# Attention scores with both sides' projections in one bank and 384-column matmuls, and x loaded transposed, in a four-layer graph network

### What does this kernel compute?

```python
for l in range(2):                       # layers 0 and 1
    m_left = einsum('bsh,oh->bso', h, W_left[l])
    m_right = einsum('bsh,oh->bso', h, W_right[l])
    u_left = einsum('bih,bjh->bij', h, m_left) / temper
    u_right = einsum('bih,bjh->bij', h, m_right) / temper
    u = u_left * adj_tri + u_left * diag_mask + u_right * swapaxes(adj_tri, 1, 2)
    delta_exp_u = exp(u) * adj
    attention = delta_exp_u / (sum(delta_exp_u, axis=2, keepdims=True) + 1e-10)
    h_lin = einsum('bsh,oh->bso', h, W_lin[l]) + b_lin[l]
    h = relu(_layer_norm(matmul(attention, h_lin), ln_a[l], ln_b[l]))
x = _layernorm(x + h)
for l in range(2):                       # layers 2 and 3
    u = einsum('bid,bjd->bij', h, h) / temper
    ...                                  # softmax, upper, diagonal and lower part with weights of their own
x = _layernorm(x + h)
```

### What was edited?

The weights of both sides are now laid out so that the projection is made on the query's side, h W, and each of the three project banks holds one block of 128 features as [right | left], 256 columns each. For row block r the scores are then one product of the features (stationary) with 384 neighbouring columns of these banks: for r = 0 the columns are right of block 0 and of block 1, then left of block 0; the operands change places. Each row block gets its own bank, and VectorE picks the side of the diagonal block within that bank. The other side's stage, its copy by ScalarE and its add by VectorE are gone. x is loaded a second time, transposed, and is split from there; the six transposes of turn/in are gone, and the row-wise x is used only for the residual.

```diff
     "pe": """
-        turn/in/0 context/3/1 project/0/0/0 project/0/0/1 project/0/0/2 value/0/0/0 score_other_side/0/0
-        turn/in/1 score/0/0 value/0/0/1 project/0/1/0 project/0/1/1 context/0/0 project/0/1/2 value/0/1/0
-        score_other_side/0/1 turn/0/0 score/0/1 value/0/1/1 project/1/0/0 project/1/0/1 context/0/1
-        project/1/0/2 value/1/0/0 score_other_side/1/0 turn/0/1 score/1/0 value/1/0/1 project/1/1/0
-        project/1/1/1 context/1/0 project/1/1/2 value/1/1/0 score_other_side/1/1 score/1/1 turn/1/0 value/1/1/1
+        turn/in/0 context/3/1 project/0/0/0 project/0/0/1 project/0/0/2 value/0/0/0 score/0/0/0
+        turn/in/1 score/0/0/1 value/0/0/1 project/0/1/0 project/0/1/1 context/0/0 project/0/1/2 value/0/1/0
+        score/0/1/0 turn/0/0 score/0/1/1 value/0/1/1 project/1/0/0 project/1/0/1 context/0/1
+        project/1/0/2 value/1/0/0 score/1/0/0 turn/0/1 score/1/0/1 value/1/0/1 project/1/1/0
+        project/1/1/1 context/1/0 project/1/1/2 value/1/1/0 score/1/1/0 score/1/1/1 turn/1/0 value/1/1/1
...
     "dve": """
         turn/in/0 finish/3/0 merge/3/1 project/0/0/0 project/0/0/1 project/0/0/2 value/0/0/0
-        score_other_side/0/0 norm/3/1 turn/in/1 score/0/0 resid/3/1 attend/0/0 value/0/0/1 stats/3/1
+        score/0/0/0 norm/3/1 turn/in/1 score/0/0/1 resid/3/1 attend/0/0 value/0/0/1 stats/3/1
         project/0/1/0 project/0/1/1 context/0/0 project/0/1/2 finish/3/1 norm/0/0 value/0/1/0
-        score_other_side/0/1 turn/0/0 score/0/1 attend/0/1 value/0/1/1 project/1/0/0 project/1/0/1 context/0/1
-        project/1/0/2 norm/0/1 value/1/0/0 score_other_side/1/0 turn/0/1 score/1/0 attend/1/0 value/1/0/1
+        score/0/1/0 turn/0/0 score/0/1/1 attend/0/1 value/0/1/1 project/1/0/0 project/1/0/1 context/0/1
+        project/1/0/2 norm/0/1 value/1/0/0 score/1/0/0 turn/0/1 score/1/0/1 attend/1/0 value/1/0/1
         project/1/1/0 project/1/1/1 context/1/0 norm/1/0 resid/1/0 project/1/1/2 stats/1/0 value/1/1/0
-        score_other_side/1/1 finish/1/0 score/1/1 turn/1/0 value/1/1/1 attend/1/1 score/2/0 context/1/1 norm/1/1
+        score/1/1/0 finish/1/0 score/1/1/1 turn/1/0 value/1/1/1 attend/1/1 score/2/0 context/1/1 norm/1/1
         mask/2/0 resid/1/1 value_right/2/0/0 value_left/2/0/0 value_left/2/0/1 turn_probs/2/0 value_right/2/0/1
...
             with sp.Fori(1, PAIRS) as i:
+                for s in per:
+                    sp.wait_ge(xT_split[s], i)
+                    load_xT(s, i)
                 for s in per:
                     sp.wait_ge(resid_used[s], i)
...
             def featured(i, item):
 
                 _, l, s, _ = item
-                pe.wait_ge(turn_free, i * TURN_N + TURN_AT[(TURN, l - 1, s, 0)] + 1)
+                if l == 0:
+                    pe.wait_ge(xT_split[s], i + 1)
+                else:
+                    pe.wait_ge(turn_free, i * TURN_N + TURN_AT[(TURN, l - 1, s, 0)] + 1)
 
             def featured_hi(i, item, k):
 
@@ -383,9 +397,9 @@
                 featured(i, item)
                 out = bank(i, item)
                 for half in range(2):
-                    side, o = divmod(2 * g + half, KC)
+                    side = 1 - half
                     last = product(out[:, half * S:(half + 1) * S],
-                                   [weight(3 * l + side, k, tile(o)) + features(s, k, slice(0, S)) for k in range(KC)])
+                                   [weight(3 * l + side, k, tile(g)) + features(s, k, slice(0, S)) for k in range(KC)])
                 last.then_inc(gemm_filled, 1)
...
-            def projected(side, k, r):
-                at = slice((side * KC + k) * S + r * P, (side * KC + k) * S + (r + 1) * P)
+            def projected(k, r):
+                at = slice(k * BANK + r * P, k * BANK + (r + ROWS + 1) * P)
                 return proj[:, 0, at], proj[:, 1, at]
 
-            def score_other_side(i, item):
-
-                _, l, s, _ = item
+            def score_attention(i, item):
+
+                _, l, s, r = item
                 out = bank(i, item)
-                for r in range(ROWS):
-
-                    both, high = out[:, 2 * r * P:(2 * r + 2) * P], out[:, 2 * r * P:(2 * r + 1) * P]
-
-                    pe.wait_ge(hi_done, i * HI_N + HI_AT[(PROJECT, l, s, 1 + r)] + 1)
-                    for k in range(KC):
-                        nc.tensor.matmul(both, projected(r, k, r)[0], hT[s][:, :, k, tile(r)], start=(k == 0), stop=False)
-                    for g in range(2) if r == 0 else (2,):
+
+                def part(k):
+                    pe.wait_ge(hi_done, i * HI_N + HI_AT[(PROJECT, l, s, k)] + 1)
+
+                def split():
+                    for g in range(KC):
                         released(pe, i, (PROJECT, l, s, g))
-                    for k in range(KC):
-                        last = nc.tensor.matmul(high, projected(r, k, r)[1], hT[s][:, 0, k, tile(r)],
-                                                start=False, stop=(k == KC - 1))
-                last.then_inc(gemm_filled, 1)
-
-            def score_attention(i, item):
-
-                _, l, s, _ = item
-                out = bank(i, item)
-                for r in range(ROWS):
-                    last = product(out[:, r * S:(r + 1) * S],
-                                   [projected(1 - r, k, r) + features(s, k, slice(0, S)) for k in range(KC)])
-                last.then_inc(gemm_filled, 1)
+                waits = ((1,), split, part) if r == 0 else ()
+                product(out[:, 0:(ROWS + 1) * P], [features(s, k, tile(r)) + projected(k, r) for k in range(KC)], *waits)\
+                    .then_inc(gemm_filled, 1)
...
+                if l == -1:
+                    act.wait_ge(xT_loaded[s], 16 * (i + 1))
+                    nc.scalar.copy(hi, xT_in[s][:, :]).then_inc(xT_hi[s], 1)
+                    return
...
-                    elif stage == OTHER:
-                        nc.scalar.copy(other_side[:, :, :], halves(product_of(now, item))[:, :, 0, :])\
-                          .then_inc(other_copied, 1)
                     elif stage == ATTEND:
-                        released(act, now, (SCORE, l, s, 0))
+                        for r in range(ROWS):
+                            released(act, now, (SCORE, l, s, r))
                         flat = scores[:, :, :].rearrange("p r j -> p (r j)")
...
-                if plain(l):
+                if l == -1:
+                    dve.wait_ge(xT_hi[s], i + 1)
+                    vec.tensor_tensor(lo, xT_in[s][:, :], hi, ALU.subtract).then_inc(xT_split[s], 1)
...
-            def add_other_side(i, item):
-
+            def score_attention(i, item):
+
+                _, l, s, r = item
                 k = GEMM_AT[item]
-                dve.wait_ge(other_copied, i * 4 + nth(item) + 1)
-                vec.tensor_tensor(other_side[:, :, :], halves(gemm_ps[k % GEMM_BANKS])[:, :, 1, :],
-                                  other_side[:, :, :], ALU.add)\
-                   .then_inc(gemm_free[k % GEMM_BANKS], 1)
-
-            def score_attention(i, item):
-
-                _, l, s, _ = item
-                k = GEMM_AT[item]
-                before = (OTHER, l, s, 0)
                 own = gemm_ps[k % GEMM_BANKS]
                 dve.wait_ge(gemm_filled, i * GEMM_N + k + 1)
-                released(dve, i, before)
                 apart(dve)
-                diag = own[:, :].rearrange("p (a j) -> p a j", j=P)[:, 0:4:3, :]
-                step(vec.copy_predicated(diag, take_side[:, :, :], other_side[:, :, :]))
-                settle()
-                vec.tensor_tensor(blocks_flat(scores), own[:, :], blocks_flat(sym[s]), ALU.mult)\
+                right, left = own[:, 0:P], own[:, ROWS * P:(ROWS + 1) * P]
+                kept, taken = (right, left) if r == 0 else (left, right)
+                step(vec.copy_predicated(kept, take_side[:, r, :], taken))
+                settle()
+                vec.tensor_tensor(scores[:, r, :], own[:, r * P:r * P + S], sym[s][:, r, :], ALU.mult)\
                    .then_inc(gemm_free[k % GEMM_BANKS], 1)
...
-        weights += [t(L0_gnn_W_left[l]), t(L0_gnn_W_right[l]), t(L0_gnn_W_lin[l])]
+        weights += [L0_gnn_W_left[l], L0_gnn_W_right[l], t(L0_gnn_W_lin[l])]
```

More of the change, by code:

```diff
@@ L23 @@
 BANK = 512
-PROJECT, VALUE, OTHER, SCORE = "project", "value", "score_other_side", "score"
+PROJECT, VALUE, SCORE = "project", "value", "score"
 LEFT, SELF, RIGHT = "value_left", "value_self", "value_right"
-GEMMS = (PROJECT, VALUE, OTHER, SCORE, LEFT, SELF, RIGHT)
+GEMMS = (PROJECT, VALUE, SCORE, LEFT, SELF, RIGHT)
 TURN, TURN_PROBS, CONTEXT = "turn", "turn_probs", "context"
@@ L50 @@
     "act": """
-        turn/in/0 finish/3/0 project/0/0/0 project/0/0/1 project/0/0/2 value/0/0/0 score_other_side/0/0
+        turn/in/0 finish/3/0 project/0/0/0 project/0/0/1 project/0/0/2 value/0/0/0
         turn/in/1 attend/0/0 value/0/0/1 project/0/1/0 project/0/1/1 project/0/1/2 finish/3/1 value/0/1/0
```

(50 more changed lines are left out.)

### Where does the old version spend its time?

How to read it: one execution, slowest core, us unless ns; L and a number is a source line. 1 busy time by engine, 2 the same in 40 slices (tenths; PEclk the granted TensorE clock), 3 DMA queues, 4 the chain that set the end, 5 groups by cost and what they waited for, 6 DMA issues and landing times.

```text
span 2215.6 us, 43136 instructions
## 1 busy us (share of the span) xinstructions
PE 2143.3 (97%) x14592; PEld 2103.4 (95%) x14592; DVE 1520.3 (69%) x4143; ACT 873.5 (39%) x1861; POOL 371.2 (17%) x592
## 2 busy tenths in 40 slices
PE   8999999999999999999999999999999999999997
PEld 8999999999999999999999999999999999999996
DVE  7767667676677766777666676667766676676775
ACT  5443443334433444333434334343343433334333
POOL 0111111111121121111211112011121111111112
PEclk9999999999999999999999999999999999999998
DMA  5010000100001010010000101000010000100000
GB/s 183 26 37 16 22 30 15 37 15 28 25 15 37 16 36 16 15 37 22 30 16 15 44 15 37 9 28 31 16 37 15 22 30 15 37 15 22 30 1 15
DMA packets 44398, 61.61 MB, mean 28 GB/s; under 512 B 3328, under 2 KB 41488, under 8 KB 44176
## 3 DMA queue, kind: packets, MB, share of 16 engines
q1 hardware_dynamic: 40592, 46.05, 6.7%
q0 software_dynamic: 3584, 12.58, 1.5%
HBM read 46.04 MB, written 12.58 MB: 26 GB/s over the span
## 4 chain that ended last, share of the span: by engine, by line
PE 85%; DVE 8%; issue 5%; ACT 1%; DVEq 0%; DMA 0%; POOL 0%; SPq 0%; ACTq 0%
PE gemm_ps L350 61%; PE ctx_ps L350 15%; PE turn_ps L462 4%; PE turn_ps L445 2%; DVE small L783 2%; PE gemm_ps L413 2%; PE gemm_ps L417 1%; DVE arena L834 1%; DVE small L787 1%; DVE arena L843 1%; ACT probsT L610 1%; DVE probsT L937 0%; DVE arena L820 0%; DVE arena L768 0%; DVE x_mid L808 0%
## 5 line engine op out<-in xcount | busy, mean ns | idle before, releaser
L350 PE MATMUL gemm_ps<-w_hi,hT 128*128 128x384 f32 x3072 | 873.9, 339 | 0.0
L350 PEld LDWEIGHTS gemm_ps<-w_hi,hT 128*128 128x128 f32 x3072 | 562.8, 188 | 0.0
L350 PE MATMUL gemm_ps<-w_lo,hT 128*128 128x384 f32 x1536 | 516.0, 336 | 0.0
L350 PE MATMUL gemm_ps<-hT,w_hi 128*128 128x256 f32 x2304 | 417.3, 283 | 6.6 <-issue 5.2
L350 PEld LDWEIGHTS gemm_ps<-hT,w_hi 128*128 128x128 f32 x2304 | 360.4, 189 | 10.7 <-issue 10.4
L551 ACT CAST proj<-gemm_ps 128x512 fp32r<-128x512 f32 (+1 forms) x320 | 174.8, 546 | 484.9 <-PE gemm_ps L350 484.9
L1003 POOL TENSOR_TENSOR small<-small,exps 128x2 f32<-128x2 f32 x192 | 143.6, 748 | 1118.1 <-DVE small L802 464.5
L350 PE MATMUL gemm_ps<-hT,w_lo 128*128 128x256 f32 x1152 | 324.5, 282 | 0.0
L350 PEld LDWEIGHTS gemm_ps<-w_lo,hT 128*128 128x128 f32 x1536 | 288.9, 188 | 0.0
L350 PE MATMUL ctx_ps<-val,probsT 128*128 128x386 f32 x1344 | 281.7, 341 | 1.1 <-issue 0.6
L682 DVE TENSOR_TENSOR proj<-gemm_ps,proj 128x512 fp32r<-128x512 f32 (+1 forms) x320 | 201.1, 633 | 91.2 <-ACT proj L551 91.2
(11 more groups left out here) (103 smaller groups left out, 2865.3 us busy)
## 6 DMA issues: line engine op xcount, KB each, us to landing
x_in<-x_dram SPq DMA_DIRECT2D x32, 384.0 KB, 3.1
out_dram<-arena POOLq DMA_DIRECT2D x32, 384.0 KB, 2.9
adj<-adj_dram SPq DMA_DIRECT2D x32, 256.0 KB, 2.8
adjT<-adjT_dram SPq DMA_DIRECT2D x32, 256.0 KB, 3.2
sym<-adjT_dram SPq DMA_DIRECT2D x32, 256.0 KB, 4.0
x_mid<-w_dram SPq DMA_DIRECT2D x28, 192.0 KB, 2.5
arena<-w_dram SPq DMA_DIRECT2D x8, 192.0 KB, 4.4
ln_rows<-lnrow_dram SPq DMA_DIRECT2D x1, 768.0 KB, 6.8
```

Source lines behind the costliest of these rows:

```text
L350: ins = nc.tensor.matmul(out, st, mv, start=(done == 0), stop=(done == len(first + last) - 1))
```

### What were the times without the change?

| what | value |
|---|---|
| time, median of 3 runs | 2216.8 us (2216.66 to 2218.17) |
| profiled execution | 2217.56 us, span 2215.6 us |
| TensorE (PE) busy | 2143.3 us, 97% of the span, 14592 matmuls |
| VectorE (DVE) busy | 1520.3 us, 69% |
| ScalarE (ACT) busy | 873.5 us, 39% |
| TensorE waits ahead of the turns at L462, "issue" | 23.6 us in 14 waits |
| TensorE waits ahead of L417 (score_other_side), for VectorE's split at L682 | 9.7 us in 16 waits |
| VectorE, predicated copy of 128x256 (L730) and product of 128x256 (L768), mean | 430 and 419 ns |
| VectorE, operation with two inputs on 128x128 (L709), mean | 284 ns |
| DMA | 61.61 MB, mean 28 GB/s |

### What did the forecast say?

The prediction took TensorE, busy 97% of the span, to bound the kernel. Its terms, 24 us (scores) + 19 (transposes) - 11 (given back), made 32 us off: 2184 us, range 2170 to 2199 us.

### Faster or slower?

The kernel now needs 1.5% less time.

The kernel after takes 2183.16 us (median), the kernel before 2217.11 us beside it. The ratio is 0.9845, 95% interval 0.9826 to 0.9865: 34 us off. One of the four executions of the kernel after took 4155.71 us, for no known cause, and is left out of the ratio; the others took 2182.57 to 2183.59 us. The change also hands the compiler's object the argument dynamic_dma_scratch_size=8192, which the cuts of the diff above do not show.

A forecast was written before the change was run, and what follows sets the result against it.

The forecast's parts named there:

- the price of the scores: Scores per layer and sample: 3.52 us becomes about 3.14 us as eighteen 384-column matmuls; 0.38 us saved 64 times, 24 us.
- both sets of x transposes come off the path (19 us): TensorE's turns of x: six transposes take 0.59 us, 32 sets are gone, 19 us saved.
- the split of x could start without TensorE: Split of x ahead of the projections: needs no TensorE work, so it should be ready in time.
- the turn-round of TensorE's queue (23.6 us in all): Idle put down to "issue" at the loop's turn, 14 times: only moves to the context that now comes first.
- 11 us given back at layer 1's last scores: Layer 1, sample 1: VectorE's first score row delays x_mid; 0.3 us lost instead of 0.38 gained, 16 x 0.68.
- The saving of 0.38 us: Scores of one layer and sample: 3.52 us before, about 3.14 us after.
- 13 had been forecast: Net for the scores, all stages: 24 us gained and 11 us given back, 13 us off.
- The way to a slower kernel: Waits of 0.7 us at every score stage, removed turns only filling VectorE's catch-up: about 2225 us; chance of slower 0.04.

### Why the time came out as forecast, and which steps did not hold

**The main cause.** TensorE sets this kernel's time (busy 97% of the span before), and its queue got shorter: 960 matmuls of 14592 are gone (768 of the scores, 192 transposes of x), though the scores have as many columns as before. With the new scores alone the kernel took 2194.94 us against 2216.7 us before, 21.8 us off; with the transposed load of x alone 2205.81 us, 10.9 us off. The parts add to 32.7 us; together they gave 34 us (2183.16 us). Of the difference 1.3 us is the stage turn/in/1, six transposes, which stands between the two score rows of layer 0's first sample only while TensorE transposes x: those scores took 3.24 us with the new scores alone and 3.16 us with both, 16 times. About 5 us of the gain are not the work of either part in itself, but of where VectorE's instructions came to lie (below).

**Right for one stage of three: the price of the scores.** The prediction took 3.52 us for the old scores of one layer and sample and 3.14 us for eighteen 384-column matmuls, from the distance of such matmuls elsewhere. The first sample's scores in layer 0, in one piece, took 3.16 us, 0.36 less than before. The second sample's in layer 0 and the first's in layer 1 took 3.25 and 3.24 us and saved only 0.28 and 0.29. There a turn stage (six transposes by TensorE) stands between the two rows, and the first matmul behind it stands 0.26 us from the next instead of 0.175; the prediction's 3.14 us had been worked out from matmuls without transposes among them, while the old 3.52 us held one such place (0.20 instead of 0.117). The columns are the same 6912; what is saved is the price of small matmuls. In the kernel before, three 128-column ones took 0.28 us from start to start (0.093 each); of 256 columns the three from 979.02 to 979.37 us took 0.117 each, the three behind the first small ones 0.133; and ten of 384 columns took 1.75 us, 0.175 each:

```profile
979.02 0.51 PE L413 MATMUL gemm_ps<-hT,proj 128*128 128x256 f32 x3
979.37 0.45 PE L417 MATMUL gemm_ps<-hT,proj 128*128 128x128 f32 x3
979.65 0.57 PE L413 MATMUL gemm_ps<-hT,proj 128*128 128x256 f32 x3
980.05 0.45 PE L417 MATMUL gemm_ps<-hT,proj 128*128 128x128 f32 x3
```

The Trainium skill's page "TensorE: Matmul & The Clock Gate", section "Back-to-back issue gap", gives N/2.4 + 2.5 ns for an isolated matmul at full clock: 56, 109 and 163 ns for these widths. The trace agrees within 8% at 256 and 384 columns and not at 128 (93 ns). For a stream of weight loads and matmuls, which this is, the same section gives about 81 ns at 128 columns, nearer to the trace. By the isolated formula, an estimate, the scores would have saved only 0.03 us for a layer and sample; measured were 0.28 to 0.36.

**Wrong: both sets of x transposes come off the path (19 us).** Only the second sample's did, 0.60 us for each pair, 9.6 us in all. The first sample's set stood at the loop's turn, and there the passage to the pair's first projection, transposes and context together, took 4.23 us before and the context alone 4.22 us after. The prediction said that the split of x could start without TensorE and would be ready. ScalarE's half was, but VectorE's waited for VectorE's own turn of the loop: 2.75 us without work in both kernels (2.72 to 3.05 over 14 turns of each), and the split is its first instruction behind it. With that split put ahead of the loop's turn the kernel took 2173.83 us, 9.3 us less than the kernel after. The prediction had counted the turn-round of TensorE's queue (23.6 us in all) and never looked at VectorE's.

**Mis-sized, and its reason wrong: 11 us given back at layer 1's last scores.** The place was right. The saving of 0.38 us did not come; scores and turn together went from 5.49 to 5.54 us, so 0.43 us for a pair, 7 us in all. The reason given was that VectorE must do a whole score row ahead of its half of x_mid. That half did end later, by 0.22 us (0.3 forecast), but it costs only about 0.05. With VectorE's half put ahead of that row the wait fell from 10.9 to 7.4 us, the turn took nearly as much longer (0.80 instead of 0.63 us, 16 times), and the kernel took 2181.87 us, within the uncertainty of the kernel after. What holds the rest of the passage is the other half of x_mid: statistics on VectorE, power on GpSimd, then ScalarE. It ended 6.87 us after the start of the values before the scores, in both kernels, and TensorE's fourth transpose started 0.05 us behind it before and with VectorE's half put first. So TensorE's matmuls there were already in the shadow of that chain. No run made the chain itself shorter; that it holds the passage is read from the traces.

**Not foreseen: waits elsewhere went away (about 9 us), and 2.4 us at the end.** The turn of layer 0's first sample had waited half-way for ScalarE (0.85 us, now 0.59), since nine wide matmuls ahead of it (1.58 us) give ScalarE more time than the twelve small ones (1.32 us): 4 us in all.

The other 5 us are 6.4 us of waiting, ahead of the turn of the probabilities of layer 2, for VectorE's masked probabilities. VectorE now finishes layer 1's last scores 0.45 us sooner, but that is not the cause: with its half of x_mid put ahead of the first score row it finished them later than before (0.49 us behind the start of the values that follow, 0.42 before), and the wait stayed away. Up to the end of the statistics of that sample's context (L783) VectorE runs at the same distance from TensorE in all the kernels. The time is lost, or not, right behind them. VectorE in the kernel before:

```profile
1039.75 0.57 DVE L783 BATCH_NORM_STATS2 small<-ctx_ps 128x6 f32<-128x384 f32 x1 [0.38 <-PE ctx_ps L350]
1040.47 0.18 DVE L787 BATCH_NORM_AGGREGATE small<-small 128x2 f32<-128x6 f32 x1 [0.15 <-DVE small L783]
1040.85 0.18 DVE L787 BATCH_NORM_AGGREGATE small<-small 128x2 f32<-128x6 f32 x1 [0.20 <-issue]
...
1041.17 1.14 DVE L820 SCALAR_TENSOR_TENSOR arena<-ctx_ps,small,ln_rows 128x384 f32<-128x384 f32 x2
```

And in the kernel after:

```profile
1023.44 0.57 DVE L776 BATCH_NORM_STATS2 small<-ctx_ps 128x6 f32<-128x384 f32 x1 [0.39 <-PE ctx_ps L361]
1024.15 0.25 DVE L780 BATCH_NORM_AGGREGATE small<-small 128x2 f32<-128x6 f32 x2
...
1024.53 1.14 DVE L813 SCALAR_TENSOR_TENSOR arena<-ctx_ps,small,ln_rows 128x384 f32<-128x384 f32 x2
```

From the start of the statistics to L820 are 1.42 us before, to L813 1.09 us after: the whole 0.33 us that this passage of TensorE got shorter. Before, VectorE stood there for 0.20 us waiting for nothing that the profile shows, in the 15 pairs of the loop; with the load alone it stood 0.5 us instead of 0.15 one instruction earlier. In these two kernels the DMA records have an 8 KB packet of instructions (queue 14) about 0.7 us later. In the kernels with the new scores that packet starts 0 to 1 us behind the start of the values after layer 1's scores, there is none here, and nothing is lost. So the cause seems to be the place where a block of VectorE's instructions ends, which the new scores moved. That is read from seven traces that agree; no run moved the instructions alone. To the scores as such these 5 us do not belong.

A compiler argument that came with the change shortened the end of the program by 2.4 us.

**The sum.** The forecast was 32 us, the measurement 34. The load was over-counted by about 10 us (19 forecast; 9.6 by the passages). The scores' own passages brought about 14 us, where 13 had been forecast: less than forecast in three stages (15 us instead of 18), and 1 us lost in the last one instead of 5. About 9 us of other waits and the argument's 2.4 us were missing from it. (These terms add up to about 35 us, 1 us more than was measured.) The total was right because these cancel, not because each term was: that it came within 2 us of the forecast is luck. The way to a slower kernel that the prediction priced at 2225 us does not come out of its terms: 64 waits of 0.7 us less the 24 us of the scores, from 2217 us, are about 2238 us. No such waits opened.

### What carries over to other kernels?

Where an engine's program is a loop, look at the loop's turn on every engine, not only on the one that bounds: an operation that stands first in an engine's body cannot start before that engine has come round, and work taken away elsewhere then brings nothing. Price matmuls by the distance between starts for each width in the trace: the same columns in fewer, wider ones are cheaper. When a stage on the bounding engine is made shorter, follow the next stage's inputs through all engines and take the one that ends last; moving one that ends earlier gains nothing. And before a wait that went away is put down to the change, follow the chain ahead of it in both traces to the place where the time was saved: it can be a stall that lies elsewhere and only happened to go.

### What did the runs show of the hardware?

- VectorE's turn of the loop cost it 2.72 to 3.05 us without work in the six kernels where the split of x stands first behind it, and 2.11 to 2.46 us where the split was put ahead of it; TensorE's left a gap of 1.3 to 2.2 us. The Trainium skill's page "Advanced Engine Details and Errata", section "Control Flow Timing", gives about 108 ns for a compare-and-branch; the gap measured here is 25 times that, and it decides. The Trainium skill's page "Runtime: NRT & Kernel Launch", section "Instruction fetch mechanics", says that a taken branch whose target isn't in the current window forces a fetch ahead of execution. The traces fit that: in each of the last 14 turns of all seven kernels one 8 KB packet of instructions (queue 14) started inside VectorE's gap, 0.8 to 1.2 us after VectorE's last instruction (0.1 to 0.4 us where the split was put ahead), and VectorE went on 1.9 to 2.2 us after the packet's start. That the packet is VectorE's is read from this timing alone.
- Inside the loop's body too VectorE lost about 0.3 us a pair behind layer 1's last statistics in the kernel before and with the load alone, 0.7 us ahead of such a packet. The kernels with the new scores have the same instructions there, but other code ahead of them, and lost nothing.
- Behind a turn of six transposes the first matmul stood further from the next than later ones do: 0.20 us instead of 0.117 at 256 columns, 0.26 instead of 0.175 at 384.
- TensorE's clock was at the lower of its two levels (1.2 GHz) behind some of the loop's gaps: a context passage of 3.2 to 4.1 us then took 4.82 us. In the trace with the transposed load alone that was so in seven of 15 passages, with the split ahead of the loop in three. It costs about 1.5 us each where nothing else waits, and it is not the same in each execution, so it is part of the spread of these kernels: of the four executions with the load alone the longest, 2210.04 us, had a mean granted clock of 0.992, the others, 2205.34 to 2205.86 us, 0.995 to 0.996.
- dynamic_dma_scratch_size=8192 moved the end of the span from 6.1 to 3.7 us after the last store's issue.
